# Two post-norm layers on eight cores: the chains merged in another order, and another plan of PSUM banks

### What does this kernel compute?

```python
# x: (2, 2048, 256)
qkv = rms(x) @ w_qkv.T; q, k, v = split(qkv, 3); q, k = rms(q), rms(k)
w = exp(k)
y = sigmoid(q) * cumsum(w * v, axis=1) / (cumsum(w, axis=1) + 1e-6)
u, g = split(y @ w_swiglu.T, 2)
x = layernorm(x + x + (u * silu(g)) @ w_out.T)
x = layernorm(x + x @ W_base + b + (x @ A_s) @ B_s + top-2 of 6 rank-16 experts)
X = silu(causal conv of 4 taps(x @ in_proj.T)); dt = softplus(X . dt_w + dt_b)
s_t = exp(-dt * exp(A_log)) * s_(t-1) + dt * Bp * X          # scan over the sequence
x = layernorm(x + ((Cp * s + Dp * X) * sigmoid(x @ gate_proj.T)) @ out_proj.T)
x = layernorm(x + top-2 of 8 swiglu experts(x) + shared swiglu(x))
```

### Which lines change?

Every chain keeps its own steps in their own order. The strings change in these places (counted in steps from 0). TensorE: steps 0 and 1 (BA becomes AB), 60 to 64, 102 to 104, 187 to 188, 265 to 266, 340 to 353. ScalarE: 168 to 170, 225 to 228, 426 to 428. VectorE: 1 to 4 (chain B's first step goes from second place to behind chain A's first and two weight pieces), 41 to 47, 140 to 143, 241 to 245, 291 to 295, 497 to 508. GpSimd: none. SyncE: steps 7 to 20, where the second loads of chains A and B are issued two and one places earlier among the weight pieces. The bank plan differs from its 43rd digit on.

```diff
--- before.py
+++ after.py
@@ -139,30 +139,30 @@
 
 
 ORDER = {
-    "PE": ("BAAAAAAAAABBBBBBBBHHAHHHHHHAAAAAAAAHBHHHHHHHHHHHHHBBBHHHHHHBBHHHHBBBHHHHLAHLHHLHHHHHHAAAAHLALHHALAAH"
-           "HHHBHBLLRBBBRLBBBBHLHHHHHRRHLRHHHRHLHLHHHHHRRRRHHHHHHHAHHHHHHRHHHRLHLRHHLLLHLHHHLLHHHAABAAAAAABBBBBB"
-           "LBBLRLRLRHHHRRHRHHHHHRRHHHHLHHHHLHHLHHRHRRHRHHHHHHHRHHHHHHRHHHRHHHTHTLHLLHHHTTLHLTLTTTRRRLLTTLLRHRHT"
-           "HHHRHHHTHHHLHHHHHRRRHLHRHHHHHHHRLHHHHHHHHHRRHHHHHHHHHHTTHTTTTHHTHHHHHTTHHHHHHHHHTHHHHHHHHHHTHHHHHHHH"
+    "PE": ("ABAAAAAAAABBBBBBBBHHAHHHHHHAAAAAAAAHBHHHHHHHHHHHHHBBBHHHHHHBHHHBHBBBHHHHLAHLHHLHHHHHHAAAAHLALHHALAAH"
+           "HHBHHBLLRBBBRLBBBBHLHHHHHRRHLRHHHRHLHLHHHHHRRRRHHHHHHHAHHHHHHRHHHRLHLRHHLLLHLHHHLLHHHAAABAAAAABBBBBB"
+           "LBBLRLRLRHHHRRHRHHHHHRRHHHHLHHHHLHHLHHRHRRHRHHHHHHHRHHHHHHRHHHRHHTHHTLHLLHHHTTLHLTLTTTRRRLLTTLLRHRHT"
+           "HHHRHHHTHHHLHHHHHRRRHLHRHHHHHHHRLHHHHHHHRRHHHHHHHHHTTHHHHTTTTHHTHHHHHTTHHHHHHHHHTHHHHHHHHHHTHHHHHHHH"
            "HHHHHHHHHHHHHHHHHHHHHHHHHHH"),
     "ACT": ("BAWWBWWAWWAAWWAAAAWBBWWABABWBAAWBHWAHHHHWHBBAAHBBAAAWHHWBHHWWHHWHHAHBWAAHAHHWWHBAWLHWHHWWHBLBHABLHHH"
-            "HHBABHHLBLBBAAAHLRHBAALHLLBRHBRBBALLHLBLLHHLLLHRLBLHLARLHHBLLBLRHHHHAHRRBLRABRRRHHRRRHRHRHAHHRLHRRRH"
-            "RLHHRRLHLHLHRHHABLAAARAABBLLBBALALRLLALBRBLHLHRHLRHLHHHHHLLHLHLRBBLLHHLBLHHRHRRRRRRRRHHHRRRRHHHRRHLR"
+            "HHBABHHLBLBBAAAHLRHBAALHLLBRHBRBBALLHLBLLHHLLLHRLBLHLARLHHBLLBLRHHHHHARRBLRABRRRHHRRRHRHRHAHHRLHRRRH"
+            "RLHHRRLHLHLHRHHABLAAARAABLBLBBALALRLLALBRBLHLHRHLRHLHHHHHLLHLHLRBBLLHHLBLHHRHRRRRRRRRHHHRRRRHHHRRHLR"
             "RHHHRHRHLHHHTTHLTLTLTTTTTTRLRRLLTTLLLLRHLRHTHLLHHLLTLHRLHLLHHRRRHRRRLHLRRHHRRRRHHRLRLRHHHHRRRRHHHHTT"
-            "TTTTTTTTHHHHHTTHHHHHHHTHHHTHHHHHHHHHHHHHHHHHH"),
-    "DVE": ("WBAWWWWAWWBWWAAAAAAAAWWBWBBBABWHBBHBAWWWHWBAHAAWAHAWHAAHBWHWAWLLLHWWHHLWLWHAWHWWLBLLLBLLBLAHBHLLBBBB"
-            "LLHLLLRRRLLLRALBLRBHAAALARRRLRAHARARRRRRLBLLBHLLLLBHLRRRLLBLBBBBRLLLHRRRHLRLRLLLLHHLLRLLRLLARRLLHLRR"
-            "LLRHRRRLRHLRRALRHHRRRRBLLLRHLLRLLLLLLLLRRRRLRHHLRLLLRLRRRLRLRRBLRRAARAAAAAALLLBBLRRLRRRLRRRRLRRLRRHL"
+            "TTTTTTTTHHHHHTTHHHHHHHTHHHHTHHHHHHHHHHHHHHHHH"),
+    "DVE": ("WAWWBWWAWWBWWAAAAAAAAWWBWBBBABWHBBHBAWWWHBAHAWAWAHAWHAAHBWHWAWLLLHWWHHLWLWHAWHWWLBLLLBLLBLAHBHLLBBBB"
+            "LLHLLLRRRLLLRALBLRBHAAALARRRLRAHARARRRRRBLLLBHLLLLBHLRRRLLBLBBBBRLLLHRRRHLRLRLLLLHHLLRLLRLLARRLLHLRR"
+            "LLRHRRRLRHLRRALRHHRRRRBLLLRHLLRLLLLLLLLRRLRRRHHLRLLLRLRRRLRLRRBLRRAARAAAAAALLLBBLRRLRRRLRRRLRRRLRRHL"
             "LRLLHHBBBRHRRRBRLBHBHRRLLRLLLLLLLHLHLRRRRRRRRRRHRLRLRLLHLRLLHRHLRRRHRRHRRRRRRLHLRLHTTLLLLLLLLLLTLTRR"
-            "RLLTRTLRLTLTTTTRRRRRTRTRRRRRLRTRTLLLLRLLTTLTTHLTTTHTRTTTTTTLTRRLHLLRRHHLLHHRRRRRHRRRHLRRRRHHLLHLLRLH"
-            "LLLLRHHLHHLRRRRRRRHRRRRHRHTTTTTTHHTTTHHHTTTTTTTTHHHHTTTTTTHTTHHTTTTTTTTTHHHHHHHHHHHHHHHHHHTTTT"),
+            "RLLTRTLRLTLTTTTRRRRRTRTRRRRRLRTRTLLLLRLLTTLTTHLTTTHTRTTTTTTLTRRLHLLRRHHLLHHRRRRRHRRRHLRRRRHHLLHLLLHL"
+            "LLRLRHHHHLLRRRRRRRHRRRRHRHTTTTTTHHTTTHHHTTTTTTTTHHHHTTTTTTHTTHHTTTTTTTTTHHHHHHHHHHHHHHHHHHTTTT"),
     "POOL": ("BAAAAHHBHBBHHHHHALHAAHHHHHHHBLBRBLHHHHRAHRHBHHBAAHLHHBHHHLHHLRAAHRHHHRHBHBHHHHLHHHHHHLTTRTLTTRHHRHHH"
              "HHHHHHTTTTHTHHTHHHHHHHHHHHHHHT"),
-    "SP": ("WBAWWWWWWAWLBWWWRAWWBWLLLLRRRRRBALLLLLRLRRRLLRRRLLRRTT"),
+    "SP": ("WBAWWWWAWWWLBWWWWRAWBWLLLLRRRRRBALLLLLRLRRRLLRRRLLRRTT"),
 }
-BANKS = ("2345672345672345672345675234652374652365235232325357462354623673567573423424565732465732645732645736"
-         "4257364257364257364532674254236754263754752647526752727534627534627354263542635274635274563274536527"
-         "4362754362754367543653476253476253476253476254762543762543762543765243764364352764352764325764325764"
-         "32576432576432576432576")
+BANKS = ("2345672345672345672345675234652374652365236535356367425364253273627645325323676452376452736452736457"
+         "3264573264573264573652743236357426345726734267342734747356247356247536425364253476253476325476352374"
+         "6527436527436524365235642735642735642735642736427365472365472723675264375275264375264375246375246375"
+         "24637524637524637524637")
 
 
 class Signal:
```

### What did one profiled run look like?

One profiled execution on the slowest core, in us unless ns is written; L12 is line 12 of the kernel. 1 busy time (PEld: TensorE's weight loads), 2 busy tenths in 40 slices (PEclk: granted clock), 3 DMA queues, 4 the chain that ended last, 5 costly groups with the idle time before them and its releaser, 6 DMA issues.

```text
span 379.8 us, 7027 instructions; the slowest of 8 cores (377.5 to 379.8 us)
## 1 busy us (share of the span) xinstructions
PE 337.0 (89%) x2475; PEld 233.5 (61%) x2475; DVE 300.7 (79%) x802; ACT 277.9 (73%) x526; POOL 117.5 (31%) x160
## 2 busy tenths in 40 slices
PE   1986979889989999999999979967877999999894
PEld 1574868777576566556785654644746656567772
DVE  2689789896779976867799997987888978986733
ACT  4689879887778889676469667947764989865541
POOL 2003424515212454533312232212343131215223
PEclk9998999999999999999999995989999999999989
DMA  6990097400200034020052005002002010000100
GB/s 168 323 311 8 17 275 242 154 2 2 44 14 2 0 58 138 3 55 2 0 90 50 2 0 58 0 3 55 0 2 56 3 28 2 1 2 2 42 3 16
DMA packets 24427, 21.17 MB, mean 56 GB/s; under 512 B 17816, under 2 KB 22680, under 8 KB 23880
## 3 DMA queue, kind: packets, MB, share of 16 engines
q1 hardware_dynamic: 24392, 20.72, 21.0%
HBM read 15.99 MB, written 0.52 MB: 43 GB/s over the span
## 4 chain that ended last, share of the span: by engine, by line
PE 41%; ACT 21%; DVE 17%; issue 9%; DMA 6%; POOL 4%; SPq 2%; POOLq 0%; ACTq 0%; DVEq 0%
PE bank L683 12%; PE bank L685 10%; PE bank L684 10%; ACT L953 5%; DVE X L1443 4%; POOL hTl L1603 3%; DMA xa<-in_x_dram 3%; ACT hTh L1054 2%; PE bank L751 2%; PE bank L890 2%; ACT Wh L961 2%; DVE sg L1396 2%; SPq L646 2%; DMA X<-in_wpack_dram 2%; ACT sg L1045 2%
## 5 line engine op out<-in xcount | busy, mean ns | idle before, releaser
L1603 POOL TENSOR_TENSOR hTl<-sg,hTh 128x256 f16<-128x256 f32 (+5 forms) x76 | 62.2, 820 | 170.0 <-ACT hTh L1054 169.7
L953 ACT ACT_TABLE_LOAD x50 | 64.2, 1283 | 5.0 <-DVE prob L1260 1.5
L683 PE MATMUL bank<-yTh,Wh 128*128 128x256 f16 (+1 forms) x192 | 60.7, 316 | 5.1 <-POOL yTl L1594 3.6
L685 PE MATMUL bank<-yTh,Wl 128*128 128x256 f16 (+1 forms) x192 | 60.6, 316 | 0.0
L684 PE MATMUL bank<-yTl,Wh 128*128 128x256 f16 (+1 forms) x192 | 60.6, 316 | 0.0
L683 PE MATMUL bank<-Wh,hTh 128*128 128x256 f16 (+1 forms) x184 | 51.2, 278 | 5.5 <-POOL hTl L1603 4.7
L1045 ACT ACTIVATE sg<-bank 128x256 f32<-128x256 f32 (+5 forms) x76 | 32.3, 426 | 26.4 <-PE bank L685 14.9
L685 PE MATMUL bank<-Wh,hTl 128*128 128x256 f16 (+1 forms) x184 | 51.0, 277 | 0.0
L684 PE MATMUL bank<-Wl,hTh 128*128 128x256 f16 (+1 forms) x184 | 50.9, 277 | 0.0
L1396 DVE SCALAR_TENSOR_TENSOR sg<-bank,sg 128x256 f32<-128x256 f32 (+5 forms) x76 | 35.3, 472 | 15.1 <-PE bank L685 7.8
L1443 DVE SCALAR_TENSOR_TENSOR X<-pj,sm,X 128x256 f32<-128x256 f32 (+1 forms) x72 | 43.2, 613 | 2.5 <-ACT X L1113 1.5
(11 more groups left out here) (180 smaller groups left out, 821.7 us busy)
## 6 DMA issues: line engine op xcount, KB each, us to landing
xa<-in_x_dram SPq DMA_DIRECT2D x8, 256.0 KB, 6.3
drive<-in_wpack_dram SPq DMA_DIRECT2D x2, 1024.0 KB, 8.5
mine_y<-in_wpack_dram SPq DMA_DIRECT2D x1, 1024.0 KB, 10.9
pj<-in_wpack_dram SPq DMA_DIRECT2D x1, 1024.0 KB, 10.5
tok<-in_x_dram SPq DMA_DIRECT2D x4, 256.0 KB, 5.8
tok<-in_x_dram SPq DMA_DIRECT2D x2, 512.0 KB, 6.6
X<-in_wpack_dram SPq DMA_DIRECT2D x1, 1014.0 KB, 12.3
pj<-in_wpack_dram SPq DMA_DIRECT2D x1, 896.0 KB, 5.8
```

The costliest lines, as they stand in the source:

```text
L683: pe.matmul(dst, lhs[0], rhs[0], start=first, stop=False, skip_group_check=True)
L685: return pe.matmul(dst, lhs[1], rhs[0], start=False, stop=last, skip_group_check=True)
L953: act.preload_act_table_set(functions)
L1603: pool.tensor_tensor(hTl[0:m, n % HR, 0:cols], sg_of(which, u, i)[0][0:m], hTh[0:m, n % HR, 0:cols], ALU.subtract).then_inc(h_lo, 1)
```

### How long did it take before?

| what | value |
|---|---|
| time, median of 3 runs | 383.34 us (382.0 to 383.43) |
| the profiled execution's own time | 381.89 us |
| its span (slowest core) | 379.8 us; the eight cores 377.5 to 379.8 us |
| granted clock, mean of each core | 0.970 to 0.977 |
| TensorE busy | 337.0 us (89%) |
| VectorE busy | 300.7 us (79%) |
| ScalarE busy | 277.9 us (73%), 64.2 us of it 50 table loads |
| GpSimd busy | 117.5 us (31%) |
| chain of waits that ended last | PE 41%, ACT 21%, DVE 17%, issue 9%, DMA 6%, POOL 4%, SP's queue 2% |

### What did the forecast say?

TensorE, busy 337.0 of 379.8 us, was taken to set the end by its work and few standstills. The terms summed as 383.3 - 1.0 - 0.3 = 382.0 us, with a range of 378.3 to 386.0 us.

### Faster or slower?

The edit cost 1.2% of the run time.

| | before | after |
|---|---|---|
| time, median | 383.04 us (382.0 to 383.43) | 387.77 us (386.57 to 388.8) |
| ratio, 95% interval | | 1.0124 [1.0089, 1.0159] |
| profiled execution, its span | 381.89 us, 379.8 us | 387.12 us, 385.1 us |
| spans of the eight cores | 377.5 to 379.8 us | 380.1 to 385.1 us |
| granted clock, mean of each core | 0.970 to 0.977 | 0.964 to 0.976 |

The account below looks back on a forecast made before the run.

Parts of the forecast that it names:

- the other swaps and the new bank plan: Changes beyond the start: they touch steps whose waits are mostly under 1 us; counted as 0.3 us, either sign possible.
- The start: TensorE's first steps, chain A first: of 4.4 us removed, 0.7 us reaches A's projections; counted as 1 us gained.
- ScalarE's wait of 2.54 us for it goes: Near the kernel's beginning: ScalarE no longer waits 2.54 us for chain A's turning, expected at about 9.6 us.
- The half-clock stretch: From 228 to 236 us, worth about 4 us: expected to stay, TensorE's order there being unchanged.
- The strongest way to slower: Start: passes over by 6 us, TensorE stands until 9.6 us, first projections at half pace, about 4 us: 385.8 us.

### Why was the prediction wrong?

The main cause of the measured outcome is the new plan of PSUM banks, and behind it one early turning on TensorE. The change as a whole measured 1.0124 [1.0089, 1.0159]. The bank plan alone, with the old order on every engine, measured 1.0062 [1.0036, 1.0087]; the one TensorE swap that puts a turning (transposing) of chain B ahead of a step of the swiglu, alone, 1.0038 [1.0021, 1.0055]. With both taken out of the changed kernel (and the swaps from 188 us on with them, which when undone alone gave nothing back: 1.0118 [1.0086, 1.0149]) it measured 1.0004 [0.9992, 1.0016]. The two add up to 1.0% of the 1.24%; the rest lies within the intervals. Below, the lag is how much later one kernel runs the same instructions than the other.

**The step that failed: "the other swaps and the new bank plan touch steps whose waits are mostly under 1 us; I count 0.3 us for them, with either sign possible".** This term measured 2.4 us for the bank plan (0.62% of 383 us) and 1.5 us for the swap (0.38%), both losses. The reasoning read the size of a change from the waits that its steps had before. That bounds what can be gained there. It bounds no loss, because a wait that a new order or bank makes wasn't in the old profile at all.

*The bank plan.* Most of it is a relabelling: 252 of the 323 tiles go to another bank, but only 35 tiles, in eight places of TensorE's order, inherit their bank from another tile than before. Two places were found to cost. At 205 us a projection of chain L took the bank that ScalarE had emptied early; now it takes one that VectorE reads behind three convolution steps, and with the plan alone TensorE stood 0.6 to 1.3 us on all eight cores where it hadn't stood. At 333 us a product of the second layer's experts waits 0.4 us for a bank that VectorE's L1405 reads. The lag between the kernels with new and old banks rises there by 0.9 and 0.6 us. The cores took 2.4 us longer on average over all runs (381.7 against 379.3 us); the other 0.9 us was not placed. The Trainium skill, "Perfetto Trace Analysis", section "Matmuls", advises that independent matmul groups rotate through different PSUM banks, so that ScalarE or VectorE empties one while the next group runs. Both plans rotate through the same six banks; the runs add that which bank a group inherits, with the order unchanged, decided 0.6% of the time, and the traces that 1.5 us of it lie where the inherited bank is read late.

*The early turning.* The prediction gave it no term of its own. With it alone the lag rises by 0.8 to 1.1 us on six cores and 2.7 us on the slowest, all between 90 and 110 us. There a 16,384-byte fetch of TensorE's instructions, which came about 3 us ahead of SyncE's four DMA transposes on every core without this swap, comes behind the first of them on 25 of 32 cores with it, and on 21 of those one transpose issue takes 1.7 to 3.4 us, where a neighbour takes 1.17 to 1.27 us. On the seven cores that have the swap but not the late fetch the lag doesn't rise (0.0 us). The Trainium skill, "Runtime: NRT & Kernel Launch", section "Instruction fetch mechanics", says that instructions come in 16 KiB blocks of 256 and that crossing a block is mostly hidden. The trace agrees on the block's size; where the fetch met the transposes it went with a longer issue and a later kernel. That the late fetch is the cause is an inference: the swap's cost is shown, and the late fetch goes with it core by core (in the four kernels with the swap 24 of 25 cores lag by 0.4 to 3.2 us more, the seven others by nothing), but no run moved the fetch by other means. Why one swap makes the fetch late by several microseconds stays open.

**The start: "so of 4.4 us removed, 0.7 us reaches the projections [...] I count 1 us".** The estimate was that with chain A first its projections begin 0.7 us earlier and the converting engines gain room. With the new start alone the kernel measured 1.0005 [0.9987, 1.0022], so the gain of 1 us isn't there (the interval allows 0.5 us of gain and 0.8 us of loss). The first half held: the waking passes ran under the input's load and chain A was turned about 4 us earlier. A's projections began at 15.44 us on the core that the estimate was made for, where 14.7 us was predicted and 15.44 us had been measured before. Two steps failed. The passes behind B's turning ended at 15.15 us instead of 14.7 us: B was turned at 11.57 us, not 11.2 us, and six passes took 2.77 us, not 2.4 us. And "ScalarE's wait of 2.54 us for it goes" did not hold: the change leaves ScalarE's order alone, B before A, so ScalarE waits 2.37 us for B's turning instead, and A's copy comes behind it; that is the last 0.29 us.

**The half-clock stretch: "I expect it to stay".** The prediction took a stretch at half clock from 228 to 236 us to be untouched. It did not stay as it was: on core 2 the granted clock there was 0.79 instead of 0.50, and a stretch at 251 us was longer. Where such stretches fall differs from core to core. The mean granted clock fell a little, from 0.970 to 0.977 on the eight cores to 0.964 to 0.976. No run isolates the cost of this, and the result doesn't need it.

**The strongest way to slower** (the early passes are over too soon, and the first projections run at half pace: 385.8 us) named the right direction for a reason whose price is small. The early passes were indeed over by 6.9 to 8.3 us, TensorE did stand until 9.5 us or longer, and half clock was granted for 3.4 or 6.8 us, beginning at 9.5 to 11.7 us, on seven of eight cores. Most of it was spent on the six waking passes (2.77 us instead of 1.47 us on core 5). On five of the eight cores the first projections kept their pitch of 0.11 to 0.12 us. On the other three the half clock reached 0.9 to 2.0 us into them, and the pitch of the first twelve was 0.14 to 0.19 us: about 1 us at most, where 4 us was feared. The run with this start alone had the same half clock and measured 1.0005 [0.9987, 1.0022]. The chance of 0.22 for slower was too small mostly because no chance was set aside for the bank plan, whose 244 changed digits of 323 were not traced to the tiles that they tie together.

### What carries over to other kernels?

- A swap or a bank plan must be judged by the waits that it can make, not by those in the old profile. For each tile list the tile whose bank it inherits and when, and on which engine, that tile is last read; only the inheritances that changed matter, and they are few (here 35 of 323).
- If one engine's order changes and the engine that takes its result keeps the old order, the gain ends at that engine's first instruction.
- Places where the lag rises point to a part of the change, but not to which of two edits that lie there: here the late swaps stood beside the rises and putting them back gave nothing. One kernel per edit settles it.

### What did the runs show of the hardware?

- A block of TensorE's instructions that arrives during a DMA transpose goes with a longer issue on SyncE's queue. The traces of the eight kernels hold 1,536 transposes on 64 cores. The 1,330 that no packet of queue 8 (which brings TensorE's instructions) overlaps took 1.17 to 1.35 us to issue; of the 206 that one overlaps, 131 took 1.6 to 3.4 us. No other transpose took that long. 21 of the 131 are those at 100 us; the others lie near 193 and 230 us, in the kernel before too. This one is on core 5 of the kernel before, with the DMA view from 190.9 to 192 us:

```profile
190.88 2.13 SPq L646 DMA_TRANSPOSE xTl<-X  x1
...
q8 instruction: 1, 0.02, 5.2%
```

  With the turning swap alone, on the cores where the packet came late at 100 us the instructions behind it ran 0.8 to 1.1 us later, on one core 2.7 us. The rows are a correlation over cores and kernels; why 75 of the 206 were not longer is open.
- Waking passes that end at 6.9 to 8.3 us and are followed by 1.4 to 3.6 us of idle TensorE didn't keep the full clock on seven of eight cores. Core 5 of the kernel after, windows (the third figure from the end is the granted clock):

```profile
9.50:12.90 3.40, 1.75 (x7) 1.38 (x8) 2.17 (x6) 0.94 (x2) 0.29 (x1) 0.50 1.02 296
12.90:16.30 3.40, 3.11 (x10) 1.07 (x9) 1.87 (x4) 2.89 (x5) 0.00 (x0) 0.50 0.95 345
16.30:24.00 7.70, 7.70 (x64) 6.77 (x64) 6.21 (x14) 5.84 (x9) 0.00 (x0) 1.00 1.01 318
```

  The level is 0.50, 1.2 of 2.4 GHz, until 16.3 us, and full from there, where the first projection is at 16.20 us. Before, with the eleven passes behind the first turning, the same core was granted 1.00 in these windows.
